# The causal mask written into the scores' PSUM banks by ScalarE, and one VectorE step moved earlier

**Profiler page.** How to read it: one execution, slowest core, us unless ns; L and a number is a source line. 1 busy time by engine, 2 the same in 40 slices (tenths; PEclk the granted TensorE clock), 3 DMA queues, 4 the chain that set the end, 5 groups by cost and what they waited for, 6 DMA issues and landing times.

```text
span 192.5 us, 3145 instructions; the slowest of 8 cores (190.1 to 192.5 us)
## 1 busy us (share of the span) xinstructions
PE 179.3 (93%) x1128; PEld 157.9 (82%) x1128; DVE 136.3 (71%) x266; ACT 94.5 (49%) x217; POOL 97.9 (51%) x58
## 2 busy tenths in 40 slices
PE   7769899999999999998999899999998999998990
PEld 7659699889888799987898789888997999876770
DVE  2748476749595969877896869594959595957733
ACT  2244649174724655293529271838164724267510
POOL 3515997919280848356633845193709390431400
PEclk9999999999999999999999999999999999999999
DMA  6699999243336161806071524334020303000003
GB/s 163 205 250 360 289 289 374 83 163 111 109 109 167 20 197 39 220 18 188 33 223 49 138 82 138 138 107 114 7 106 0 112 0 109 0 0 3 0 0 111
DMA packets 7664, 23.22 MB, mean 121 GB/s; under 512 B 864, under 2 KB 1248, under 8 KB 7648
## 3 DMA queue, kind: packets, MB, share of 16 engines
q1 hardware_dynamic: 7648, 23.01, 38.9%
HBM read 22.49 MB, written 0.52 MB: 120 GB/s over the span
## 4 chain that ended last, share of the span: by engine, by line
DVE 53%; PE 15%; ACT 13%; DMA 7%; issue 6%; POOL 3%; SPq 2%; DVEq 0%; ACTq 0%; POOLq 0%
ACT s_ps L652 9%; DVE rot_q L783 9%; DVE probs L834 7%; DMA raw_v<-w_v 7%; DVE pT_lo L840 5%; DVE q_ps L774 5%; DVE q_full L791 5%; PE y_ps L541 5%; DVE attn_lo L844 4%; DVE minus_max L820 4%; DVE rot_k L798 3%; DVE minus_max L822 3%; POOL wv_lo L271 3%; DVE s_ps L818 2%; PE y_ps L411 2%
## 5 line engine op out<-in xcount | busy, mean ns | idle before, releaser
L271 POOL TENSOR_TENSOR wq_lo<-raw_q,wq_hi 128x1024 fp32r<-128x1024 f32 x15 | 35.9, 2393 | 59.4 <-ACT wq_hi L609 54.8
L652 ACT ACTIVATE s_ps<-s_ps,minus_max 128x128 f32<-128x128 f32 x64 | 25.3, 397 | 47.4 <-DVE minus_max L822 47.4
L271 POOL TENSOR_TENSOR wo_lo<-raw_o,wo_hi 128x1024 fp32r<-128x1024 f32 x16 | 38.0, 2376 | 15.8 <-ACT wo_hi L609 15.8
L361 PE MATMUL q_ps<-xT_hi,wq_hi 128*128 128x256 f32 x120 | 31.0, 289 | 4.6 <-DVE q_full L791 2.8
L361 PE MATMUL q_ps<-xT_lo,wq_hi 128*128 128x256 f32 x120 | 30.0, 283 | 0.0
L361 PEld LDWEIGHTS q_ps<-xT_hi,wq_hi 128*128 128x128 f32 x120 | 22.7, 189 | 5.7 <-issue 3.6
L541 PE MATMUL y_ps<-wo_hi,attn_hi 128*128 128x512 f32 x64 | 25.8, 403 | 0.3 <-DVE attn_lo L844 0.3
L541 PE MATMUL y_ps<-wo_lo,attn_hi 128*128 128x512 f32 x64 | 25.4, 397 | 0.0
L541 PE MATMUL y_ps<-wo_hi,attn_lo 128*128 128x512 f32 x64 | 25.3, 395 | 0.0
L828 DVE RECIPROCAL row_inv<-row_sum 128x4 f32<-128x4 f32 x16 | 2.8, 178 | 30.7 <-ACT s_ps L652 30.7
L660 ACT ACTIVATE pT_hi<-s_ps 128x768 fp32r<-128x768 f32 x16 | 13.0, 812 | 22.4 <-PE s_ps L497 22.2
(11 more groups left out here) (131 smaller groups left out, 372.0 us busy)
## 6 DMA issues: line engine op xcount, KB each, us to landing
raw_q<-w_q SPq DMA_DIRECT2D x16, 512.0 KB, 4.1
raw_o<-w_o SPq DMA_DIRECT2D x16, 512.0 KB, 4.0
raw_k<-w_k SPq DMA_DIRECT2D x8, 256.0 KB, 4.6
raw_v<-w_v SPq DMA_DIRECT2D x2, 512.0 KB, 13.1
spare<-w_v SPq DMA_DIRECT2D x2, 512.0 KB, 12.0
x_sb<-x SPq DMA_DIRECT2D x2, 256.0 KB, 2.9
tab<-tables SPq DMA_DIRECT2D x1, 320.0 KB, 10.5
tab<-tables SPq DMA_DIRECT2D x1, 256.0 KB, 10.0
```

The lines of the kernel that those rows point to most:

```text
L271: nc.gpsimd.tensor_tensor(dst, src, hi.bitcast(F32), ALU.subtract).then_inc(done, 1)
L361: yield i, lambda: nc.tensor.matmul(dst, parts[w][:, c, :], xs[:, c, :], start=(i == 0), stop=(i == len(passes) - 1))
L652: a = nc.scalar.activation(s, s, ACT.Exp, bias=minus_max[:, rows, h:h + 1], accum_out=row_sum[:, rows, h:h + 1])
```

**Timings so far.**

| | before |
|---|---|
| median of 3 runs | 205.08 us (193.73 to 205.33) |
| the profiled execution | 194.29 us, span 192.5 us |
| busy: TensorE / VectorE / ScalarE / GpSimd | 93% / 71% / 49% / 51% |
| chain of waits, share of the span | VectorE 53%, TensorE 15%, ScalarE 13% |
| granted TensorE clock, mean of the slowest core | 0.999 |
| pT_hi (L660), 128x768, mean of one | 812 ns |
| mask matmul (L484) start to the start of the next matmul (L486), timeline | 106.50 to 106.61 us |
| starts of pT_lo (L840) in four steps on end, timeline | 98.67, 107.84, 118.83, 128.02 us |

**Task.**

```python
xn = _layernorm(x, axis=-1)
...
q = (hidden_states @ wq.T).reshape(bsz, q_len, H, HD).transpose(0, 2, 1, 3)
...
scores = jnp.einsum('bhqd,bhkd->bhqk', q, k) / math.sqrt(HD)
...
scores = scores * scale
causal = jnp.where(qpos[:, None] >= kpos[None, :], 0.0, jnp.finfo(jnp.float32).min)
scores = scores + causal.astype(dt)
probs = jax.nn.softmax(scores.astype(jnp.float32), axis=-1).astype(dt)
attn = jnp.einsum('bhqk,bhkd->bhqd', probs, v)
...
g = _silu(_L0_ffn_ref(xn, L0_ffn_router_w, L0_ffn_A, L0_ffn_B))
x = x + s * g
```

**Change tried.** From pair 2 on the two mask matmuls of a pair are left out. ScalarE writes a float32 pattern (128 columns of zeros and two blocks of the mask, broadcast over both heads) into the scores' banks ahead of time, as one activation of 128x768, and the score matmuls add to that. GpSimd makes the pattern at the start. The write for pair t+1 stands on ScalarE between the high part of pair t-1 and the exponents of pair t, and waits for the low part of pair t-1. The turns of the probabilities are written as matmuls with `start` set for the first block of a bank alone. In VectorE's steps the low part of the attention output (`attn_low(t - 1)`) stands ahead of `normalise_rows(t)` in place of behind it.

```diff
+            nc.gpsimd.memset(seed[:, 0:P], 0.0).then_inc(seed_done, 1)
+            for m in range(2):
+                nc.gpsimd.affine_select(seed[:, P * (m + 1):P * (m + 2)], zeros[:, :], [[-1, P]], ALU.is_ge, MASKED, base=0,
+                                        channel_multiplier=1).then_inc(seed_done, 1)
...
+                if t >= 2:
+                    pe.wait_ge(seeded, t - 1)
                 for h in range(2):
                     bank = s_ps[t % 2][:, h, :]
-                    nc.tensor.matmul(bank[:, P:ROWS], ident_b[:, :], mask[:, :, :].rearrange("p m k -> p (m k)"),
-                                     start=True, stop=False, skip_group_check=True)
+                    if t < 2:
+                        nc.tensor.matmul(bank[:, P:ROWS], ident_b[:, :], mask[:, :, :].rearrange("p m k -> p (m k)"),
+                                         start=True, stop=False, skip_group_check=True)
...
-                        mm = nc.tensor.transpose(s_ps[t % 2][:, h, c:c + P], p[:, c:c + P], ident[:, :])
+                        mm = nc.tensor.matmul(s_ps[t % 2][:, h, c:c + P], p[:, c:c + P], ident[:, :], start=(c == 0),
+                                              stop=True, is_transpose=True, skip_group_check=True)
...
+            def seed_scores(t):
+                if t == 2:
+                    act.wait_ge(seed_done, 3)
+                act.wait_ge(pT_ready, t - 1)
+                nc.scalar.activation(s_ps[t % 2][:, :, 0:ROWS], seed[:, :].unsqueeze(1).to_broadcast([P, 2, ROWS]), ACT.Copy)\
+                    .then_inc(seeded, 1)
...
                 probs_high(t - 1)
+                seed_scores(t + 1)
                 exponents(t, 0)
...
             probs_high(a - 1)
+            seed_scores(b)
             exponents(a, 0)
...
+                attn_low(t - 1)
                 normalise_rows(t)
-                attn_low(t - 1)
```

More of the change, by code:

```diff
@@ L114, in build @@
         ident_b = sb("ident_b", [P, P], BF16)
+        seed = sb("seed", [P, ROWS])
         ar = sb("ar", [P, DC, AR])
@@ L169, in build @@
         experts_in, b_in = sem("experts_in"), sem("b_in")
-        ones_done, ident_done, mask_done, identb_done, lower_done = sem("ones_done"), sem("ident_done"), sem("mask_done"), sem("identb_done"), sem("lower_done")
+        ones_done, ident_done, mask_done, identb_done, lower_done, seed_done = sem("ones_done"), sem("ident_done"), sem("mask_done"), sem("identb_done"), sem("lower_done"), sem("seed_done")
         x_in = [sem(f"x_in{t}") for t in range(TILES)]
@@ L190, in build @@
         vhi_done, v_ready = sem("vhi_done"), sem("v_ready")
+        seeded = sem("seeded")
         scores_done, unscaled, max_done = sem("scores_done"), sem("unscaled"), sem("max_done")
```

**After the run.** The kernel now needs 2.6% less time.

| | before | after |
|---|---|---|
| median of 6 runs | 193.96 us (193.56 to 205.33) | 189.17 us (188.05 to 206.06) |
| the same without the runs above 200 us | 193.65 us | 188.72 us |
| ratio, 95% interval | | 0.974 [0.970, 0.978] |
| span of the profiled execution | 192.5 us | 186.8 us |
| busy: TensorE / VectorE / ScalarE / GpSimd | 93 / 71 / 49 / 51% | 95 / 74 / 57 / 53% |

What follows compares the result with a forecast made beforehand. It took VectorE and ScalarE's chain as the bound, TensorE after the change: 2.8 us of waits, 3.1 of masks and a little more, about 6.3, less 1.4 in the closing, net 4.9 from 194.3, so 189.4 us, range 186.5 to 200.

Steps and rivals of the forecast that it cites:

- The move takes 0.68 us out of VectorE's chain and fits into an idle time: Steady steps: attn_low's input is ready at 102.31 us, VectorE idles until 103.14; alone, up to 1.36 us a pair of steps.
- TensorE cannot follow that: Steady steps: TensorE cannot follow the full 1.36 us and then sets the pace, about 19.1 us a pair against 20.18.
- TensorE's waits: Steady steps: TensorE's idle time for VectorE's finished query, about 0.64 us a pair, 2.8 us over 13 steps, would be gained.
- the masks, 3.1 us: Steady steps: mask matmuls taken off TensorE, 0.11 us each, 0.44 us a pair of steps, 3.1 us in all.
- The seed costs 0.81 us and fits in a steady step: ScalarE's mask write, priced as pT_hi, fits between pT_lo's end (108.79 us) and the exponents (110.08), some 0.45 us to spare.
- In the closing pairs the seed does not fit, and 1.4 us are lost: Closing pairs: pT_lo ends at 170.58 us, so ScalarE's mask write pushes the exponents from 169.75 to about 171.4; 1.4 lost.
- The named way to a slower time: Thirteen steps: exponents about a microsecond late in each, time near 198 us; chance of slower by over 2% 0.10.

**Why the prediction was right or wrong.**

The forecast was 189.4 us and the time is 189.17, but the sum behind it had its gains in the wrong place. The main cause of the measured outcome is the move, on VectorE, of the low part of the attention output ahead of the normalisation. With this order changed and nothing else, the kernel took 186.97 us, 0.968 of the time before; with ScalarE's write of the mask pattern (the seed) in place of the mask matmuls, but VectorE's old order, it took 196.07 us, 1.013 of it. So the seed with the masks gone, the larger part of the change, gave nothing: without the move it cost 1.3%, and on top of the move the ratio went from 0.968 to 0.974, with intervals that overlap ([0.964, 0.972] and [0.970, 0.978]). Beside the move alone, the slowest core of the whole change gained 1.1 us in the steps, lost 1.4 in the closing pairs, and lost another 1.4 behind them, where its TensorE clock fell; why that clock fell is not shown.

Each step of the software pipeline works on one pair of heads and holds one reciprocal on VectorE; a pair of steps is a short and a long one. Below, the thirteen steps are the time from the first reciprocal to the fourteenth, and the closing stretch runs from there to the next one.

**The move takes 0.68 us out of VectorE's chain and fits into an idle time: right.** The low part moved into the time in which VectorE idled for the exponents, and a step became 0.6 us shorter in both kinds of step (9.18 to 8.58 and 11.00 to 10.40 us).

**TensorE cannot follow that, so that the gain is TensorE's waits, 0.64 us a pair of steps and 2.8 us in all, and the masks, 3.1 us, and TensorE then sets the pace at 19.1 us a pair: this is the step that failed, in its sizes and in the engine that it has as the pace.** The move alone gave 6.1 us in the thirteen steps (134.0 to 127.9), not 2.8 and a little; taking the masks off TensorE on top gave 1.1 us (127.9 to 126.8), not 3.1. (The 3.1 counts all 28 masks; 24 of them, 2.6 us at the same price, lie in these steps.) A pair of steps of the changed kernel takes 18.98 us, and that is VectorE's chain: with the masks of the last pair alone put back on TensorE the steps took the same (126.9 us), and the chain of waits was VectorE's for 51% of the span and TensorE's for 16%. Two readings were wrong.

First, TensorE's room was taken from the idle column, where the ends of matmuls are modelled. The kernel before shows 0.64 us of idle in front of the query projection:

```profile
107.04 0.38 PE L488 MATMUL s_ps<-k_full,q_full 128*128 128x128 f32 x2
108.07 0.36 PE L361 MATMUL q_ps<-xT_hi,wq_hi 128*128 128x256 f32 x1 [0.64 <-DVE q_full L791]
```

The two lines of the same step with only the move made, where TensorE no longer waits:

```profile
103.36 0.39 PE L488 MATMUL s_ps<-k_full,q_full 128*128 128x128 f32 x2
103.50 0.36 PE L361 MATMUL q_ps<-xT_hi,wq_hi 128*128 128x256 f32 x1
```

From start to start it is 1.03 us against 0.14, so the gap was worth 0.89 us, not 0.64. TensorE's own work for a pair of steps, masks included, is then 19.29 us (20.18 less 0.89), and with the move alone the pairs that TensorE paced took 19.27 us (19.50 in the one with two extra turns on TensorE, L444), not the 19.54 that followed from the idle column. The Trainium skill, Perfetto Trace Analysis, section "Identifying the Most-Contended Engine", warns that the busy share of matmuls is not a good measure of how close TensorE is to its limit, because they are pipelined. What this trace shows in that direction is an idle time, 0.64 us by the profile against 0.89 from start to start.

Second, the masks were priced as if TensorE would be the pace with and without them. Their 0.44 us, as forecast, would bring TensorE's pair from 19.27 to about 18.83 (an estimate), but VectorE's chain needs 18.98. Only 0.29 us could be had in most of the later pairs (19.27 less 18.98; 0.40 in the one that took 19.50), and next to nothing in the early ones, where the move alone already gave 19.03 us. With the old order in VectorE the masks' time turned into waiting: the thirteen steps took 134.0 us with and without them, and TensorE's longest wait for the query went from 0.7 to 0.9 us. The section of the Trainium skill named above calls the engine with the highest occupancy the most contended one and says to optimise it first; here that was TensorE (93%, weight loads 82%, VectorE 71%), and the measurement differs: work taken off TensorE alone gave nothing, an order changed on VectorE gave 3.2%.

**The seed costs 0.81 us and fits in a steady step: right.** It took 0.82 us, and ScalarE still waited 0.44 us for the row maxima behind it, against 0.45 forecast.

**In the closing pairs the seed does not fit, and 1.4 us are lost: right in the mechanism, near in size.** The closing stretch took 9.77 us with the seed and 8.18 with only the last pair's seed left out, 1.59 us. Since the move itself gives 0.60 us there (8.78 to 8.18), which the sum had left out, the stretch grew by 0.99 us.

The balance, on the cores that ended last (192.5 us before, 186.8 after): 7.2 us gained in the thirteen steps (6.3 forecast, though 19.1 in place of 20.18 a pair would have made 7.0), 1.0 us lost in the closing (1.4 forecast), 1.2 us lost behind it and 0.7 us gained before the first step, neither of which the forecast had. The core with the fallen clock took 1.5 us longer behind the closing than the other seven; it ended only 0.5 us after the next one (186.3 us), which had started its steps 1.0 us later. That the sum came out right is luck: the surplus of the move, 2.9 us, and the shortfall of the masks, 2.0, nearly cancelled.

The named way to a slower time, a seed of over 2 us or one that waits for its bank so that the exponents begin late in every step, did not occur in the steps; its mild form is the closing, and with the seed but not the move the kernel was in fact 1.3% slower.

**What to carry to other kernels.**

When two engines are nearly level, price a saving on each by the chain that it shortens: here an instruction moved into an idle time on the pacing chain was worth 6.1 us, and work taken off the other engine at most the difference of the two, 0.29 us in most pairs of steps. Read how far a pipelined engine can follow from start to start of its instructions, not from the idle that the profile shows, and look at the last steps by themselves: the ScalarE write, free in the steady steps, cost 1.59 us where the order of the work was another; with the last write alone left out the kernel took 185.51 us, against 186.97 with the move alone. When a change has two parts, run each alone.

**What the runs showed of the hardware.**

In the closing of the changed kernel every core's TensorE waits 1.2 us for the probabilities, and on one core of eight its clock then fell. Before it fell, on core 2, TensorE had waited 1.22 us for the probabilities and, after eight matmuls, 0.32 us for the low part of the attention output. The same window on two cores (us; then busy time and instructions of TensorE, its weight loads, VectorE, ScalarE, GpSimd; granted clock; DMA share; GB/s), core 2 first, core 6 second:

```profile
168.70:172.50 3.80, 3.72 (x9) 2.93 (x10) 2.61 (x6) 3.32 (x9) 0.41 (x1) 0.55 0.00 0
```

```profile
168.70:172.50 3.80, 3.48 (x15) 2.40 (x14) 2.61 (x7) 3.36 (x11) 0.00 (x0) 1.00 0.00 0
```

Core 2 did 9 matmuls in that window, at a mean granted clock of 0.55. Core 6 did 15 at 1.00, though it runs 1.0 us behind; in the same stretch of its own work, 169.68 to 173.48 us, it did 19. On core 2 the timeline shows the distance:

```profile
170.04 0.63 PE L551 MATMUL y_ps<-wo_hi,attn_hi 128*128 128x512 f32 x1
170.47 0.63 PE L551 MATMUL y_ps<-wo_lo,attn_hi 128*128 128x512 f32 x1
170.89 0.63 PE L551 MATMUL y_ps<-wo_hi,attn_lo 128*128 128x512 f32 x1
...
178.48 0.40 PE L551 MATMUL y_ps<-wo_lo,attn_hi 128*128 128x512 f32 x1
178.72 0.40 PE L551 MATMUL y_ps<-wo_hi,attn_lo 128*128 128x512 f32 x1
```

From start to start it is 0.43 us in the dip, the lower level (1.2 GHz), and 0.24 us later at the higher one (2.4 GHz). The Trainium skill, TensorE: Matmul & The Clock Gate, section "Wait — 56ns, not 53.3ns?", gives 426.7 ns for 512 columns at the lower level, with which the trace agrees, and 215.7 ns at the higher one, where the trace shows 0.23 to 0.24 us.

The stretch from pair 15 to the end took 16.12 us on core 2 and 14.55 to 14.64 us on the other seven. With the seed but not the move, where every core's TensorE has the same wait of 1.2 us, one core of eight took 16.07 us there; with the move alone, and with the last pair's seed left out, all sixteen cores took 14.57 to 14.71 us, and there TensorE does not wait for the probabilities. That the wait of 1.2 us sets the clock back is therefore likely but not shown: the other cores waited as long and kept it. The other runs of the changed kernel have no profile; in those at 188.05, 188.93 and 189.40 us the core that ended last had the same mean clock as core 2, 0.989, but where in the kernel it fell is open.
